# Who begins the stores of the normalised results: SyncE or GpSimd

### Which function is being tuned?

```python
q = _heads(x @ Wq + bq); k = _heads(x @ Wk + bk); v = _heads(x @ Wv + bv)
scores = jnp.einsum('bhqd,bhkd->bhqk', q, k) / np.sqrt(64)
probs = softmax(scores + jnp.where(adj, 0.0, -9e15)[:, None])
ctx = jnp.einsum('bhqk,bhkd->bhqd', probs, v)   # heads put side by side again
out = _layernorm(x + ctx @ Wf + bf)             # eps 1e-5
```

### What does the change do?

In steps 1 to 14 GpSimd itself begins the store of each result that it has normalised, right behind the normalisation, from its own queue: 108 stores in all. SyncE begins only the stores of the last twenty results, which count on a semaphore of their own; the waits at the end are adapted. The waits of SyncE for the 108 results go with their stores; the reload of a slot still waits for `y_stored`.

```diff
+        late_y_stored = sem("late_y_stored")
...
-            def store_y(s, e):
-                n = s * SET + e
-                if isinstance(n, int) and n in BY_SCALAR:
+            def store_late_y(n):
+
+                e = n % SET
+                if n in BY_SCALAR:
                     sp.wait_ge(scalar_y_ready, BY_SCALAR.index(n) + 1)
-                elif isinstance(n, int) and n == BATCH - 1:
+                else:
                     sp.wait_ge(last_y_ready, 1)
-                else:
-                    past(sp, y_ready, n)
-                sp.dma_start(out[bass.ds(n, 1), :, :].rearrange("b p d -> p (b d)"), x_slot(n, e)
-                             ).then_inc(y_stored[e], DMA)
+                sp.dma_start(out[n], x_slot(n, e)).then_inc(late_y_stored, DMA)
...
                 for e in range(GROUP):
-                    store_y(s - 1, e)
-                for e in range(GROUP):
                     load_x(s, e)
                 if is_step(s, LAST - 1):
                     load_late_x(1)
-                else:
-                    for e in range(GROUP, SET):
-                        store_y(s - 1, e)
...
-                for e in range(GROUP, SET):
-                    store_y(s - 2, e)
-                for e in range(SET):
-                    store_y(s - 1, e)
-                for e in range(SET):
-                    store_y(s, e)
+                for n in range(LATE - GROUP, BATCH):
+                    store_late_y(n)
...
             for e in range(SET):
-                sp.wait_ge(y_stored[e], DMA * SETS)
+                sp.wait_ge(y_stored[e], DMA * (SETS - (2 if e < GROUP else 3)))
+            sp.wait_ge(late_y_stored, DMA * (BATCH - LATE + GROUP))
...
+            def store_y(s, e):
+                n = s * SET + e
+                past(pool, y_ready, n)
+                pool.dma_start(out[bass.ds(n, 1), :, :].rearrange("b p d -> p (b d)"), x_in[:, e, :]
+                               ).then_inc(y_stored[e], DMA)
...
                 for e in range(GROUP if is_step(s, LAST - 1) else SET):
                     normalise_y(s - 1, e)
+                    store_y(s - 1, e)
```

### What did one profiled run look like?

One profiled execution on the slowest core, in us unless ns is written; L12 is line 12 of the kernel. 1 busy time (PEld: TensorE's weight loads), 2 busy tenths in 40 slices (PEclk: granted clock), 3 DMA queues, 4 the chain that ended last, 5 costly groups with the idle time before them and its releaser, 6 DMA issues.

```text
span 988.6 us, 26961 instructions
## 1 busy us (share of the span) xinstructions
PE 981.8 (99%) x7644; PEld 904.2 (91%) x7644; DVE 704.8 (71%) x2525; ACT 644.3 (65%) x2105; POOL 619.5 (63%) x636
## 2 busy tenths in 40 slices
PE   9999999999999999999999999999999999999997
PEld 8889898998989989899898998989989899998997
DVE  5555768586785866868677686776867768676797
ACT  5777748558395583956749477494864848658665
POOL 3232757667676666666766567765777657767475
PEclk9999999999999999999999999999999999999999
DMA  7567674856658566585766847568385674865765
GB/s 176 107 148 177 180 214 129 233 151 205 197 139 229 155 199 188 152 226 145 201 185 163 226 126 219 173 181 233 96 239 163 186 218 111 241 194 165 237 197 172
DMA packets 346233, 179.82 MB, mean 182 GB/s; under 512 B 228944, under 2 KB 329936, under 8 KB 346192
## 3 DMA queue, kind: packets, MB, share of 16 engines
q1 hardware_dynamic: 344128, 177.95, 65.1%
q10 hardware_dynamic: 2064, 1.38, 0.5%
HBM read 104.14 MB, written 75.10 MB: 181 GB/s over the span
## 4 chain that ended last, share of the span: by engine, by line
PE 98%; DVE 1%; issue 1%; ACT 0%; POOL 0%; POOLq 0%; DVEq 0%
PE scores_ps L552 19%; PE scores_ps L554 18%; PE scores_ps L553 18%; PE scores_ps L711 9%; PE scores_ps L600 8%; PE scores_ps L610 6%; PE work_ps L552 4%; PE work_ps L554 4%; PE work_ps L553 4%; PE work_ps L711 3%; PE work_ps L610 3%; PE work_ps L600 1%; DVE stats L953 0%; PE work_ps L788 0%; DVE mean_var L962 0%
## 5 line engine op out<-in xcount | busy, mean ns | idle before, releaser
L1213 ACT ACTIVATE probs<-probs,neg_max 128x128 f32<-128x128 f32 x768 | 297.8, 397 | 22.2 <-DVE neg_max L908 22.2
L1445 POOL TENSOR_TENSOR probs<-probs,inv_sum 128x768 f32<-128x768 f32 x128 | 204.3, 1622 | 98.2 <-DVE inv_sum L935 98.2
L1440 POOL TENSOR_SCALAR x_in<-x_in,mean_var,rstd 128x384 f32<-128x384 f32 x108 | 178.9, 1657 | 20.5 <-POOL rstd L1430 20.5
L927 DVE STREAM_TRANSPOSE p_turned<-probs 128x768 f32<-128x768 f32 x123 | 119.9, 974 | 76.9 <-DMA p_out<-p_turned 61.5
L908 DVE CUSTOM_DVE_ANT_0 probs<-scores_ps,mask_bias 128x128 f32<-128x128 f32 x640 | 137.9, 287 | 46.2 <-PE scores_ps L600 46.2
L1430 POOL TENSOR_TENSOR rstd<-var_eps,minus_half 128x1 f32<-128x1 f32 x116 | 65.2, 562 | 141.1 <-DVE var_eps L971 141.0
L1213 ACT ACTIVATION_READ_ACCUMULATOR probs<-probs,neg_max 128x1 f32 x768 | 150.6, 196 | 0.0
L1228 ACT COPY v_next<-scores_ps 128x384 f32<-128x384 f32 x92 | 44.1, 481 | 142.6 <-PE scores_ps L554 141.6
L1424 POOL TENSOR_TENSOR x_in<-x_in,bias_row 128x384 f32<-128x384 f32 x116 | 114.5, 1021 | 0.0
L895 DVE TENSOR_TENSOR xT_lo<-xT,xT_hi 128x768 fp32r<-128x768 f32 x62 | 74.5, 1238 | 45.1 <-ACT xT_hi L1194 45.0
L552 PE MATMUL scores_ps<-wv_hi,xT_hi 128*128 128x384 f32 x282 | 94.6, 336 | 0.0
(11 more groups left out here) (174 smaller groups left out, 2493.6 us busy)
## 6 DMA issues: line engine op xcount, KB each, us to landing
pT<-p_out SPq DMA_DIRECT2D x504, 96.0 KB, 2.8
p_out<-p_turned SPq DMA_DIRECT2D x123, 384.0 KB, 3.0
x_blocks<-in_x SPq DMA_DIRECT2D x372, 64.0 KB, 2.3
x_in<-in_x SPq DMA_DIRECT2D x116, 192.0 KB, 2.9
out<-x_in SPq DMA_DIRECT2D x116, 192.0 KB, 1.9
adj_u<-in_adj SPq DMA_DIRECT2D x32, 64.0 KB, 2.2
x_blocks<-in_x SPq DMA_DIRECT2D x4, 192.0 KB, 3.3
xT<-in_x SPq DMA_DIRECT2D x4, 192.0 KB, 3.7
```

Source lines behind the costliest of these rows:

```text
L927: nc.vector.transpose(turned(s, e).rearrange("p b h j -> p h b j"), probs[:, e, :, :].rearrange("p h (b k) -> p h b k", b=BLOCKS)).then_in ...
L1213: last = nc.scalar.activation(probs[:, e, h, :], probs[:, e, h, :], ACT.Exp, bias=neg_max[:, e, h:h + 1], scale=-1.0, accum_out=row_sum[:, ...
L1440: nc.gpsimd.tensor_scalar(x_slot(n, e), x_slot(n, e), mean_var[:, at, 0:1], rstd[:, at, 0:1], ALU.subtract, ALU.mult).then_inc(y_ready, 1)
L1445: nc.gpsimd.tensor_tensor(probs[:, e, :, :], probs[:, e, :, :], inv_sum[:, e, :].unsqueeze(2).broadcast_to([P, HEADS, SEQ]), ALU.mult).the ...
```

### What were the times without the change?

| what | value |
|---|---|
| median of 3 runs | 990.55 us (990.53 to 990.72) |
| the profiled execution's own time | 990.45 us |
| its span | 988.6 us |
| TensorE (PE) busy | 981.8 us, 99% |
| VectorE (DVE) busy | 704.8 us, 71% |
| ScalarE (ACT) busy | 644.3 us, 65% |
| GpSimd (POOL) busy | 619.5 us, 63% |
| granted TensorE clock | 0.999 |
| normalisations by GpSimd, line 1440 | 108 of 1657 ns |
| stores out<-x_in by SyncE's queue | 116 of 192 KB, 1.9 us to landing |

### What was predicted before the run?

The prediction took TensorE to bound the kernel, busy 981.8 us of a 988.6 us span. With 0 added and 0 removed on its path, the sum was 990.6 us, range 989.4 to 994.5 us.

### Faster or slower?

Run time went up by 0.61%.

The kernel after the change takes 996.59 us as the median of six runs (996.34 to 997.2), the kernel before, run beside it, 990.63 us (990.1 to 990.9). The ratio is 1.0061, with a 95% interval of 1.0048 to 1.0074: it is slower by 6.0 us. The profiled execution has a span of 995.5 us, against 988.6 us before.

A forecast was written before the change was run, and what follows sets the result against it.

The forecast's parts named there:

- TensorE bounds the kernel in the steps: Everywhere the change acts, TensorE was said to set the time, busy 981.8 us of a 988.6 us span.
- SyncE's saved waits and issues: On SyncE, 109.8 us of waiting and 108 stores of about 0.52 us removed, off TensorE's path, so counted 0.
- GpSimd's extra work hides in its idle time: First and last four stores of a step cost 2 to 4 us each; waits of 5.70 and 6.2 us absorb them.
- is the start and the tail, where the program is unchanged: At most 6.8 us lies outside TensorE's work, most of it in the start and tail, where the program is unchanged.
- The way that I named for the other side: Issues of 2 us or more delay VectorE's turns, then TensorE, in 13 steps: 12 us added, 1,002 us; slower's chance 0.20.

### Why was the prediction wrong?

I forecast no change, 990.6 us with at most 994.5; it is 996.6 us, slower by 6.0 us.

The main cause, outright: at the end of the program each engine drains, that is, waits for its own older work. GpSimd's drain took 0.66 us before and takes 9.51 us after, since it also settles the 108 transfers that GpSimd has issued, at 82 ns each, (9.51 - 0.66) / 108. It starts at 985.7 us, just ahead of GpSimd's last instruction, which ends at 986.3, and it ends at 995.2, while the engine that used to end the program, SyncE, is ready at 989.0: 6.2 us of waiting. With that drain alone left out of the changed kernel it took 990.66 us, as the kernel before (990.57).

- That TensorE bounds the kernel in the steps, so that SyncE's saved waits and issues give nothing: this held. TensorE has no gap from 130 to 930 us, before or after, and the stretch from the first scores to those of the last steps is 860.49 us before and 860.41 us after. SyncE's 109.8 us of waiting for GpSimd's results were worth 0. Nor were they saved: SyncE now waits 147.0 us for the stores to land before it loads the slots again, and that reaches TensorE as little.
- That GpSimd's extra work hides in its idle time: this held, but the term was too small. Four stores were put at 2 to 4 us; at 0.64 us to issue and about 0.66 us of waiting for the normalisation, they cost about 5.2 us. Behind the last four of a step, 0.95 of 6.2 idle us are left, and behind the first four 0.61 of 5.70 us.
- That what lies outside TensorE's work "is the start and the tail, where the program is unchanged": this step failed. The source of the tail hardly changes, and the instructions that end the program do not change at all, but what one of them has to do depends on what its engine has done since the start. I took the tail for a constant and so priced it at 0; the sum lacked a term of 108 x 0.082 = 8.9 us, of which 2.6 us are hidden behind SyncE's last store (988.4 - 985.8, where GpSimd's drain ended before).
- The way that I named for the other side, that the issues push VectorE's turns back and reach TensorE in each step, with about 1,002 us, is not what happened, although the time did end on that side.

Three more runs show the rule. With only the last four stores on GpSimd its drain took 1.01 us, wholly hidden, and the kernel 990.87 us. With 56 stores on it the drain took 5.26 us, ended 2.0 us behind SyncE, and the kernel took 992.38 us. With all 108 and a further drain in each step, in a place where GpSimd waits 4 us for VectorE anyway, the last drain took 0.99 us and the kernel 990.64 us; a drain in the middle of that run, behind eight new stores, ended some 0.7 us behind GpSimd's own work, and the first, behind none, less than 0.1 us.

### What carries over to other kernels?

In these kernels the transfers that GpSimd began left a debt that its next drain paid, at the end of the program if nothing had paid it before. Where a program ends with such a drain, count them (here 82 ns each) and set that against the time by which the engine that ends last comes behind GpSimd (here 2.6 us, some 30 transfers). If there are more, leave them on another queue, put a drain of GpSimd where it is idle, or, where the program waits for every store to land anyway, end it without GpSimd's drain (990.66 us here). When the busy engine shows no wait, also price what stands behind its last instruction; an unchanged last line is not a constant.

### What did the runs show of the hardware?

The last drain of GpSimd took 662, 1012, 5263 and 9510 ns behind 0, 4, 56 and 108 of its transfers, and 991 ns behind 108 of which 104 had been followed by an earlier drain. In each of them some 0.6 us is the wait for GpSimd's last instruction. An issue by GpSimd kept it busy for 643 ns, and its stores landed 2.7 us after the issue, against 1.9 us for the same stores by SyncE in the kernel before. SyncE's drain took 7 ns in every kernel.
